# causal multi-query attention: the causal mask moved from TensorE to VectorE, query tiles turned by DMA, the opening reordered

**Profile.** The page is one execution under the profiler, slowest core; times in us unless marked ns, Lnnn a source line. Parts: engine busy times, 40 slices in busy tenths (PEclk is TensorE's granted clock), DMA queues, the critical chain, the costliest instruction groups (busy, mean ns, idle before and its releaser), DMA issues. The chain is left out here.

```text
span 2791.4 us, 41723 instructions
## 1 busy us (share of the span) xinstructions
PE 2320.7 (83%) x15744; PEld 1134.9 (41%) x15744; DVE 1989.0 (71%) x3793; ACT 1532.9 (55%) x2071; POOL 876.0 (31%) x942
## 2 busy tenths in 40 slices
PE   6887579999999999778754992999999999964695
PEld 2232334344344444356553770222223222254474
DVE  7999857578677777655683226999999999577232
ACT  6776365656556555343431321588888888752231
POOL 4666311011011011020154542571533601135444
PEclk8999789999999999989866995899999999976898
DMA  3000000000000000000202312303122131021323
GB/s 110 0 0 1 20 1 1 1 1 1 1 1 1 1 1 1 3 4 1 79 32 60 106 59 81 65 13 65 25 43 43 30 60 16 9 91 36 88 91 126
DMA packets 167336, 95.32 MB, mean 34 GB/s; under 512 B 111457, under 2 KB 151649, under 8 KB 167137
## 3 DMA queue, kind: packets, MB, share of 16 engines
q1 hardware_dynamic: 157920, 73.50, 10.8%
q0 software_dynamic: 9216, 19.15, 2.0%
HBM read 32.42 MB, written 35.03 MB: 24 GB/s over the span
## 5 line engine op out<-in xcount | busy, mean ns | idle before, releaser
L2653 DVE TENSOR_REDUCE full_mxh<-full_p 128x1 f32<-128x512 f32 x1024 | 623.1, 681 | 32.7 <-PE full_p L2744 32.4
L2588 ACT ACTIVATE full_PT<-full_p 128x1024 f32<-128x1024 f32 x512 | 524.1, 1024 | 131.7 <-PE full_p L2756 119.5
L2744 PE MATMUL full_p<-full_KT,full_QT 48*128 48x512 bf16 x1024 | 349.7, 395 | 20.4 <-issue 15.6
L1035 DVE TENSOR_TENSOR mqa_sums<-mqa_sums,mqa_pT 128x1024 f32<-128x1024 f32 x224 | 309.1, 1420 | 59.7 <-ACT mqa_pT L945 47.1
L2773 PE MATMUL full_pO<-full_PT,full_V 128*9 128x256 f32 x4096 | 317.5, 382 | 10.6 <-ACT full_OT L2570 7.7
L945 ACT ACTIVATE mqa_pT<-mqa_pS 128x1024 f32<-128x1024 f32 x224 | 220.9, 1024 | 178.8 <-PE mqa_pS L1200 134.8
L2756 PE MATMUL full_p<-full_QM,full_KT 64*128 64x512 bf16 x1024 | 310.1, 383 | 0.8 <-DVE full_mxh L2653 0.8
L1200 PE MATMUL mqa_pS<-mqa_qT,mqa_kT 128*128 128x512 f16 x1152 | 278.5, 380 | 0.0
L853 POOL TENSOR_TENSOR mqa_q<-mqa_qn,mqa_q 128x1024 f16<-128x1024 f32 x32 | 76.3, 2385 | 637.4 <-DVE mqa_q L1011 637.4
L1821 ACT ACTIVATE moe_QKV<-moe_ps 128x512 f32<-128x512 f32 (+1 forms) x192 | 99.1, 526 | 257.6 <-PE moe_ps L2184 256.1
L1218 PE MATMUL mqa_pO<-mqa_pT,mqa_kv 128*64 128x512 f32 x896 | 217.6, 607 | 0.0
(11 more groups left out here) (440 smaller groups left out, 3873.0 us busy)
## 6 DMA issues: line engine op xcount, KB each, us to landing
moe_rows<-rows_in SPq DMA_DIRECT2D x32, 264.0 KB, 4.7
moe_W<-in_moe_w SPq DMA_DIRECT2D x32, 256.0 KB, 3.1
parts<-zeros SPq DMA_DIRECT2D x32, 256.0 KB, 4.3
rows_in<-zeros SPq DMA_DIRECT2D x20, 264.0 KB, 5.1
moe_HA<-parts SPq DMA_DIRECT2D x8, 512.0 KB, 6.6
moe_odd<-parts SPq DMA_DIRECT2D x8, 512.0 KB, 7.3
parts<-moe_y,moe_place POOLq DMA_INDIRECT x160, 2.2
moe_rows<-rows_in SPq DMA_DIRECT2D x16, 132.0 KB, 4.7
```

Of the source, the lines that this page charges most:

```text
L1035: dve.tensor_tensor(total, total, exps(g, half), ALU.add).then_inc(s["summed"], 1)
L2588: act.activation(PT[:, j % 4, :], p2[:, 2 * (j % 2):2 * (j % 2) + 2, :].rearrange("p a c -> p (a c)"), ACT.Exp).then_inc(s["exped"], 1)
L2653: dve.tensor_reduce(mxh[:, u % 2, j // 2, 1 - j % 2, half:half + 1], bank_of(key), AX.X, ALU.max)\
L2744: pe.matmul(bank_of(key), QT[rows, b % 2, pr, bass.ts(qt, P)], KT[rows, b % 2, pr, bass.ts(half, 512)], start=True, stop=True).then_inc(s[ ...
```

**Starting point.**

- time, median of 3 runs: 2796.73 us (2793.65 to 2797.88)
- profiled execution, own time: 2793.16 us
- its span in the trace: 2791.4 us
- PE busy over the span: 2320.7 us (83%)
- DVE busy over the span: 1989.0 us (71%)
- ACT busy over the span: 1532.9 us (55%)
- POOL busy over the span: 876.0 us (31%)
- first scores of the attention block: 382.5 us
- last scores of the attention block: 1161.2 us

**Reference program.**

```python
def _L0_attn_b_ref(x, g1, Wq, Wkv, Wout, g2):
    xn = layernorm(x, g1)
    q = xn @ Wq.T
    kv = xn @ Wkv.T
    k, v = (kv[..., :DIM_HEAD], kv[..., DIM_HEAD:])
    q = q.reshape(b, n, HEADS, DIM_HEAD).transpose(0, 2, 1, 3)
    q = q * SCALE
    q, k = (l2norm(q), l2norm(k))
    q, k = (q * srt, k * srt)
    sim = jnp.einsum('bhid,bjd->bhij', q, k)
    sim = jnp.where(causal_mask, max_neg, sim)
    attn = jax.nn.softmax(sim.astype(jnp.float32), axis=-1).astype(sim.dtype)
    out = jnp.einsum('bhij,bjd->bhid', attn, v)
    out = out.transpose(0, 2, 1, 3).reshape(b, n, HEADS * DIM_HEAD)
    out = out @ Wout.T
    return layernorm(out, g2)
...
x = x + _L0_attn_b_ref(_layernorm(x, axis=-1), L0_attn_b_g1, L0_attn_b_Wq, L0_attn_b_Wkv, L0_attn_b_Wout, L0_attn_b_g2)
```

**Change tried.** The bf16 tile `below` and its two matmuls on each half of a diagonal pair go. A tile `seen` of ones and zeroes (128 x 1024, f32) is made by GpSimd, and VectorE multiplies the exponentials of a diagonal pair by it in place, half by half; the product with the values and the running sum wait for that on diagonal pairs. The `T` side work on TensorE and the ScalarE copies behind it go; the sync engine's queue turns each query tile with two transposing DMAs straight from the f16 queries to `qT`. ScalarE writes the raw queries with the even heads of a half ahead of the odd ones, and the tile of squares gets a second buffer. At the start the keys' and the first two query tiles' inverse roots are made in one chain of small operations, and the first query tile is scaled ahead of the splitting of the keys.

```diff
-    BELOW = -(2.0 ** 23)
...
-        below = sb("below", [P, 4, P], BF16)
+
+        seen = sb("seen", [P, 8, P])
...
-        qraw, qsq, qn = sb("qraw", [P, NQ, NH, DH]), sb("qsq", [P, NH, DH]), sb("qn", [P, NH, DH])
+        qraw, qsq, qn = sb("qraw", [P, NQ, NH, DH]), sb("qsq", [P, 2, NH, DH]), sb("qn", [P, NH, DH])
-        qss, qrs, qtmp = (sb(n, [P, NQ * NH]) for n in ("qss", "qrs", "qtmp"))
+
+        ss, rs, rtmp = (sb(n, [P, BTILES + NQ * NH]) for n in ("ss", "rs", "rtmp"))
+        of_queries = lambda lo, hi: slice(BTILES + lo * NH, BTILES + hi * NH)
...
+        q_turned = [sem(f"q_turned{t}") for t in range(NQ)]
...
-        opening += [("K", 0, 0, 0), ("K", 0, 0, 1)] + [("T", 0, t, c) for t in range(2) for c in range(2)]
+        opening += [("K", 0, 0, 0), ("K", 0, 0, 1)]
...
-            late[g + 8] += both("T", b, 4)
-            early[g + 10] += both("T", b, 5)
-            early[g + 13] += both("T", b, 6)
-            early[g + 18] += both("T", b, 7)
-                early[1] += both("T", 0, 2)
-                early[3] += both("T", 0, 3)
...
+        def wait_turned(eng, b, t):
+            eng.wait_ge(q_turned[t], 32 * (b + 1))
...
+                for b, t in tiles:
+                    sp.wait_ge(s["q_split"], tile_of[b, t] + 1)
+                    if b > 0:
+                        sp.wait_ge(s["s_made"], 2 * last_pair[b - 1, t] + 2)
+                    for c in range(2):
+                        heads = slice(HB * c, HB * c + HB)
+                        sp.dma_start_transpose(qT[:, t, heads, :], q2[:, t % 2, heads].rearrange("p h c d -> p (h c d)"))\
+                          .then_inc(q_turned[t], 16)
...
-                pool.memset(below[:], 0.0).then_inc(s["ones_made"], 1)
+                pool.wait_ge(s["chain"], STATS)
+                pool.memset(seen[:], 1.0).then_inc(s["ones_made"], 1)
                 pool.memset(pick[:], 0.0).then_inc(s["ones_made"], 1)
                 pool.memset(spread[:], 0.0).then_inc(s["ones_made"], 1)
                 pool.wait_ge(s["ones_made"], 3)
-                pool.affine_select(out=below[:], in_=below[:], compare_op=ALU.is_ge, fill=BELOW, base=0,
-                                   pattern=[[0, 4], [1, P]], channel_multiplier=-1).then_inc(s["ones_made"], 1)
...
+                pool.affine_select(out=seen[:], in_=seen[:], compare_op=ALU.is_ge, fill=0.0, base=0,
+                                   pattern=[[0, 8], [1, P]], channel_multiplier=-1).then_inc(s["ones_made"], 1)
...
-                        if n > 0 and c == 0:
-                            act.wait_ge(s["q_summed"], n)
+                        if n > 1 and c == 0:
+                            act.wait_ge(s["q_summed"], n - 1)
                         heads = slice(HB * c, HB * c + HB)
-                        act.activation(qraw[:, t, heads, :].rearrange("p h d -> p (h d)"), bank, ACT.Copy)
-                        act.activation(qsq[:, heads, :].rearrange("p h d -> p (h d)"), bank, ACT.Square)\
-                           .then_inc(s["px_act"], 1)
-                    else:
-                        act.activation(qT[:, t, HB * c:HB * c + HB, :].rearrange("p h q -> p (h q)"), bank.bitcast(F16),
-                                       ACT.Copy).then_inc(s["px_act"], 1)
+
+                        by_parity = lambda v: v.rearrange("p (r i) d -> p i r d", r=2)
+                        pairs_of = bank.rearrange("p (i r d) -> p i r d", r=2, d=DH)
+                        act.activation(by_parity(qraw[:, t, heads, :]), pairs_of, ACT.Copy)
+                        act.activation(by_parity(qsq[:, t % 2, heads, :]), pairs_of, ACT.Square).then_inc(s["px_act"], 1)
...
-                def keys_scale(b):
+                def keys_sums(b):
                     k = kv[:, b % 2, :, 0:DH]
                     wait_taken(dve, ("KV", b, 0, 1))
                     step(dve.tensor_tensor(ksq[:], k, k, ALU.mult))
-                    step(dve.tensor_reduce(kss[:], ksq[:], AX.X, ALU.add))
-                    step(dve.tensor_scalar(kss[:], kss[:], 1e-24, None, ALU.max))
-                    newton_rsqrt(dve, step, krs[:], kss[:], ktmp[:])
-                    step(dve.tensor_scalar(krs[:], krs[:], UNIT, None, ALU.mult))
+                    step(dve.tensor_reduce(ss[:, 0:BTILES], ksq[:], AX.X, ALU.add))
+                    step(dve.tensor_scalar(ss[:, 0:BTILES], ss[:, 0:BTILES], 1e-24, None, ALU.max))
+
+                def unit_scales(c):
+                    newton_rsqrt(dve, step, rs[:, c], ss[:, c], rtmp[:, c])
+                    step(dve.tensor_scalar(rs[:, c], rs[:, c], UNIT, None, ALU.mult))
...
-                    dve.tensor_reduce(qss[:, bass.ts(t, NH)], qsq[:], AX.X, ALU.add).then_inc(s["q_summed"], 1)
+                    dve.tensor_reduce(ss[:, of_queries(t, t + 1)], qsq[:, t % 2], AX.X, ALU.add).then_inc(s["q_summed"], 1)
+
+                def query_limits(b, lo, hi):
+                    c = of_queries(lo, hi)
+                    dve.wait_ge(s["q_summed"], tile_of[b, hi - 1] + 1)
+                    step(dve.tensor_scalar(ss[:, c], ss[:, c], 1e-24 / 256, None, ALU.max))
 
                 def query_norms(b, lo, hi):
-                    c = slice(lo * NH, hi * NH)
-                    dve.wait_ge(s["q_summed"], tile_of[b, hi - 1] + 1)
-                    step(dve.tensor_scalar(qss[:, c], qss[:, c], 1e-24 / 256, None, ALU.max))
-                    newton_rsqrt(dve, step, qrs[:, c], qss[:, c], qtmp[:, c])
-                    step(dve.tensor_scalar(qrs[:, c], qrs[:, c], UNIT, None, ALU.mult))
+                    query_limits(b, lo, hi)
+                    unit_scales(of_queries(lo, hi))
...
-                        wait_made(dve, ("T",) + tiles[n - 2] + (1,))
-                    r = qrs[:, bass.ts(t, NH)].rearrange("p (h o) -> p h o", o=1).to_broadcast([P, NH, DH])
+                        wait_turned(dve, *tiles[n - 2])
...
+                def mask_half(g, half):
+                    b, qt, kt = pairs[g]
+                    if g == 0 and half == 0:
+                        dve.wait_ge(s["ones_made"], 4)
+                    dve.wait_ge(s["exped"], 2 * g + half + 1)
+                    v = exps(g, half).rearrange("p a c -> p (a c)")
+                    dve.tensor_tensor(v, v, seen[:].rearrange("p a q -> p (a q)"), ALU.mult).then_inc(s["masked"], 1)
+
                 def add_half(g, half):
                     b, qt, kt = pairs[g]
                     r = ring_place[2 * g + half]
-                    dve.wait_ge(s["exped"], 2 * g + half + 1)
+                    if kt == qt:
+                        dve.wait_ge(s["masked"], 2 * units.index((b, qt)) + half + 1)
+                    else:
+                        dve.wait_ge(s["exped"], 2 * g + half + 1)
...
-                keys_scale(0)
-                keys_split(0)
+
+                keys_sums(0)
                 query_sums(0, 0)
                 query_sums(0, 1)
-                query_norms(0, 0, 2)
+                query_limits(0, 0, 2)
+                unit_scales(slice(0, of_queries(0, 2).stop))
                 query_scale(0, 0)
+                keys_split(0)
                 query_scale(0, 1)
...
-                            keys_scale(b + 1)
+                            keys_sums(b + 1)
+                            unit_scales(slice(0, BTILES))
...
-                    for use in early[g] + late[g]:
+                    for use in early[g]:
+                        if taker(use) == "px_dve":
+                            take(use)
+                    if pairs[g][1] == pairs[g][2]:
+                        mask_half(g, 0)
+                        mask_half(g, 1)
+                    for use in late[g]:
...
-                pe.wait_ge(s["ones_made"], 10)
...
-                    elif kind == "T":
-                        pe.wait_ge(s["q_split"], tile_of[b, t] + 1)
-                        for j in range(HB):
-                            at = j // 2 + 4 * (j % 2)
-                            ins = pe.transpose(bank.bitcast(F16)[:, bass.ts(at, P)],
-                                               q2[:, t % 2, HB * c + j].rearrange("p c d -> p (c d)"), identh[:])
                     elif kind == "S":
+                        pe.wait_ge(s["ones_made"], 10)
...
-                        wait_taken(pe, ("T", b, qt, 1))
+                        wait_turned(pe, b, qt)
                         wait_taken(pe, ("K", b, 0, 1))
...
-                                            start=(v == 0), stop=(v == 1 and kt < qt))
-                    if kt == qt:
-                        for c in range(2):
-                            ins = pe.matmul(pS[:, half, c, :], core.identb[:], below[:].rearrange("p a q -> p (a q)"),
-                                            start=False, stop=True)
+                                            start=(v == 0), stop=(v == 1))
                     ins.then_inc(s["s_made"], 1)
...
-                        pe.wait_ge(s["exped"], 2 * g + half + 1)
+                        if kt == qt:
```

(26 more changed lines are left out.)

**Forecast.** TensorE was taken to bound the attention block's body. Body gain 52 us, plus 5 from the opening, less 2 at the end, made 55 us less: 2742 us predicted, range 2722 to 2768.

**Effect.** About level: a run takes 0.43% less time than it did.

| | before | changed |
|---|---|---|
| time, median of 6 runs each | 2796.34 us (2793.65 to 2798.61) | 2784.58 us (2781.16 to 2786.83) |
| ratio | 1 | 0.9957, 95% interval 0.9945 to 0.9969 |
| span of the profiled execution | 2791.4 us | 2785.1 us |
| first scores of the attention block | 382.5 us | 372.1 us |
| last scores of the attention block | 1161.2 us | 1145.7 us |

What follows compares the result with a forecast made beforehand.

Steps and rivals of the forecast that it cites:

- TensorE bounds the body: Attention block, 382 to 1163 us: TensorE busy 754.7 of 781 us, 97%, so its work was taken to set the time.
- VectorE stays under TensorE: Attention block body: VectorE rises to 650 us in about 728, against 685 us left on TensorE.
- 70 us of TensorE's time removed: Attention block body: mask matmuls (38 us) and query transposes (34 us) go, some 70 us without the opening's transposes.
- The new idle time of TensorE: Diagonal pairs: values wait for the mask product, mostly hidden, adding 15 to 20 us to 26 us of idle time.
- 91 us of new work on VectorE: Attention block: 64 mask multiplications, 128 x 1024 in f32, each priced like a running sum's addition at 1.42 us.
- both are now above 90%: Attention block body: busy shares claimed for TensorE and VectorE after the change, with VectorE taking its work in order.
- A granted clock of 1.00: TensorE's clock in the attention block's body from 382 to 1163 us, as read before the change.
- The DMA turning: Query tiles in the body: transposing DMAs land 3.2 us after issue, tiles are scaled three pairs ahead, so no cost.
- The opening: Before the first scores, 42 us: scores come some 8 us earlier, of which VectorE's backlog leaves about 5.
- the last mask adds 2 us: End of the attention block: the last mask product lengthens the time by 2 us.
- The way to slower that was named: VectorE becomes the limit; 32 diagonal pairs each stall TensorE over 2.5 us, 80 us against 70 saved; chance 0.03.

**Why the prediction was wrong.**

The direction was right; the size, 55 us forecast and 12 measured, was not.

The main cause of the measured outcome: the mask products cost more on VectorE than the mask matmuls did on TensorE, because at two of the eight query tiles of a batch what TensorE does next hangs on VectorE's list of work. Without any mask the kernel takes 2747.6 us. With the mask on TensorE and all else of the change it takes 2763.4, so there the mask costs 16 us; with the mask on VectorE it takes 2784.6, so there it costs 37. Moving it loses 21 us, and the turning by DMA and the new opening gain 32.

- **"TensorE bounds the body", taken from a busy share of 97% over 781 us, and "VectorE stays under TensorE". This is the step that failed.** It compared sums over the whole block (685 against 650 us), while the load is uneven. A tile's time is read here as the distance between two inverses of the row sums, of which VectorE takes one in each query tile; the tiles of a batch are counted from 0 to 7. In tile 7, where the next batch's queries are scaled, VectorE was busy for 38.96 of 42.80 us in the second batch already before the change, as long as TensorE with 38.86, and for 43.44 of 44.20 after it. Over the four batches tile 7 went from 160.9 us to 170.3, and tile 3 from 88.9 to 96.3, while all the other tiles together fell from 521.9 to 503.9. Leaving out only the 24 mask products at tiles 0, 3 and 7 gave 24 us, leaving out the other 40 gave 10. At tile 3 VectorE is not full (80% busy with the products); there they lengthen the way from the exponentials to the inverse, for which TensorE waits.
- **How the missing 43 us divide.** Without its terms for the mask on VectorE the sum of the forecast is 75 us, 70 for the removed work and 5 for the opening; the kernel without any mask gained 48. So some 27 us are missing because the removed work was worth less. The products were put at 15 to 20 us and 2 at the end and cost 37, some 17 more.
- **70 us of TensorE's time removed.** This term was too big, in two ways. From the first inverse to the last, TensorE's busy time fell from 745.7 us to 694.2 in the kernel without any mask, by 52 us and not 70. A group's busy time holds the tail of a pipelined matmul that the next group's first one overlaps: where TensorE does bound the tiles, a mask was worth 0.86 us a tile (tile 6 fell from 36.90 to 36.04), so at most 28 us for 32 tiles and not 38, and taking away the turning took tile 5 from 34.3 to 33.4 us. And of the 52 us only 36 came out as time (771.7 to 735.7 us), as TensorE's idle time rose by 16 even with no product on VectorE. Tiles 3 and 7 took 82.8 and 155.5 us with the mask on TensorE and 82.7 and 155.6 with none: in tile 7 VectorE was busy for 38.96 of 41.00 us either way, and in tile 3 the time that the mask matmuls gave back went into a wait of 0.83 us for VectorE's additions.
- **The new idle time of TensorE, put at 15 to 20 us and laid to values that wait for their mask.** TensorE's idle time rose by 39 us, from 26.0 to 65.3 between the first inverse and the last, and it does so without such values, too. With the products written to a tile that nobody reads, and values that wait for nothing new, the kernel took 2787.5 us. The cost is the place that a product takes in an in-order list: whatever stands behind it (additions that free ScalarE's buffers and go into the row sums, the inverse of the row sums) comes later.
- **91 us of new work on VectorE.** This was too high: the 1.42 us mean of the additions holds those that were held up by GpSimd. A product takes 1.22 us, so 78 us. The error was on the safe side and did not help, for the place counted and not the sum. Beside it, "both are now above 90%" did not follow from the forecast's own figures: 650 of 728 us is 89%.
- **Nothing was said of GpSimd.** Its subtraction of the queries' high part holds up VectorE: two additions take 2.36 us alone and 4.29 beside it, which makes 6.06 us of VectorE for a pair for which TensorE needs 3.70. No kernel was run without it, so what it costs in all is not known. The Trainium skill, "SBUF — State Buffer", section "SBUF: two separate sides", says that VectorE and GpSimd share one pair of ports as an exclusive lock, and that a VectorE operation with two SBUF inputs takes it only against a GpSimd operation that reads SBUF. The trace agrees: the additions have two SBUF inputs and run from 1.21 us to 3.38.
- **The clock.** A granted clock of 1.00 was assumed to stay. It was 0.98, 0.99 and 0.97 in the last three of the stretches read. In tile 3 of the second batch, after TensorE had waited 2.10 us for an inverse, eight value matmuls took 3.62 us where they had taken 1.94, at a granted clock of 0.53, near the lower of the two levels, 1.2 and 2.4 GHz. That tile lasted 25.70 us; in the third batch, with the same wait and no fall of the clock, it lasted 24.03. The Trainium skill, "TensorE: Matmul & The Clock Gate", section "What's actually happening", says that the clock is throttled by default and that TensorE's activity releases it; by that rule, waits can make themselves dearer, and the trace agrees for one such wait and shows another that did not. How much of the 37 us is the clock was not separated; from the first inverse to the last, the same 4240 matmuls kept TensorE busy for 705.2 us with the products and for 694.2 without, so an estimate from these two is about 11.
- **The DMA turning was right:** the transfers land in 3.2 us, and TensorE waited for one once, 1.5 us. The opening was forecast to give 8 us, of which 5 would stay: first scores came 10.4 us earlier and the first inverse 8.6.
- **The end, "the last mask adds 2 us".** The last tile took 37.8 us against 32.5. The mask put the last two additions beside GpSimd's closing row work, where they took 6.11 us.
- **The way to slower that was named** (every diagonal tile stalls TensorE) had the right engine, but the stalls sat mainly at two places of eight.

The ledger, from the inverses: 8.6 us from the opening and 18.0 from tiles 0, 1, 2, 4, 5 and 6, less 7.4 at tile 3 and 9.4 at tile 7, is 9.8 us at the last inverse, beside 11.8 us in the medians. The two profiled executions lie only 6.3 us apart: behind the last inverse the changed kernel's took 1628.3 us and the other's 1624.8, in work that the change does not touch.

**What to carry to other kernels.**

Before work is moved from the busiest engine to the second busiest, cut the stage by its own period (here a query tile) and read each engine's busy time in every cut: where the second engine stands above 90% in one of them, work added there can cost its full price or more (two products of 1.22 us made tile 7 of the second batch 3.2 us longer), and work removed from the first engine gives little (3.5 us of transposes less on TensorE made that tile 1.8 us shorter without the products, and no shorter with them). The share alone does not find every such place: tile 3, with VectorE at 77% before, lost 7.4 us over the four batches. So follow also what the first engine waits for there, and whether the added work stands ahead of it in the second engine's list. Price a removed matmul group by the distance between two starts, not by the group's busy time. When two changes arrive together, time them apart: here one half was worth 32 us and the other lost 21.

**What the runs showed of the hardware.**

- VectorE's additions and GpSimd's subtraction hold each other up and do not share: the subtraction takes 2.13 us when it comes first and 3.04 us when an addition has just begun, and the additions beside it take 3.98 and 4.29 us a pair and not 2.36.
- Transposing DMAs of a 128 x 1024 f16 tile within SBUF land in 3.2 us (3.0 to 4.9) beside a TensorE that is busy for over 90% of the time; the median score matmul took 379 ns before and after, so no slowing of matmuls by these transfers was seen.
- Work that does nothing for the output costs as much as work that does: 64 products into an unread tile took the kernel from 2747.6 to 2787.5 us, and 64 that mask took it to 2784.6.
